# Outer products of a graph's adjacency in three bfloat16 parts, with one multiplication of the weights on GpSimd

### What does this kernel compute?

```python
def gin_layer(x, src, dst, ew, w1, b1, w2, b2):
    msg = x[src] * ew[:, None]
    agg = jax.ops.segment_sum(msg, dst, num_segments=x.shape[0])
    h = agg + x
    h = jax.nn.relu(h @ w1 + b1)
    return h @ w2 + b2
...
h = jnp.maximum(_layernorm(x, axis=-1), 0.0)
x = x + gin(h, edge_index, edge_weight, ...)      # three gin_layer calls, relu between
h = jnp.maximum(_layernorm(x, axis=-1), 0.0)
x = x + gat(h, edge_index, node_vec, ...)         # three attention layers
```

### What does the change do?

Each edge weight is split into three bfloat16 parts that add up to the float32 weight exactly; a one-hot is exact in bfloat16 already. The two one-hots of a group are written by one `tensor_tensor` each for all 16 destinations, in bfloat16, and the narrow one is multiplied by each of the three parts: parts 0 and 1 on VectorE, part 2 on GpSimd (`third_parts`). TensorE does three bfloat16 products per destination, summed in PSUM, instead of one float32 product. Sources and weight parts are kept twice side by side (`twice`), so that the innermost step of each operand is 1 over two elements. One set of semaphores is used for two signals that came at different times (`turns_known`), which makes room for the two new ones.

```diff
-        lane_i, lane = sb("lane_i", [P, P], I32), sb("lane", [P, P])
+        lane_i, lane = sb("lane_i", [P, P], I32), sb("lane", [P, P], BF16)
...
+        hi_two, lo_two = ([sb(f"{n}{u}", [P, P, 2], BF16) for u in range(3)] for n in ("hi_two", "lo_two"))
+        w_two = [[sb(f"w_two{u}_{k}", [P, P, 2], BF16) for k in range(WEIGHT_PARTS)] for u in range(3)]
...
+        def pairs(ap):
+            return ap.rearrange("p q (h e) -> p q h e", e=2)
+
+        def lanes(width):
+            return lane[:, 0:width].rearrange("p (h e) -> p h e", e=2).unsqueeze(1).to_broadcast([P, GROUP_DST, width // 2, 2])
+
+        def each(two, c, width):
+            return two[:, c * GROUP_DST:(c + 1) * GROUP_DST, :].unsqueeze(2).to_broadcast([P, GROUP_DST, width // 2, 2])
...
+            def third_parts(u):
+                for c in range(GROUPS):
+                    n = c % PART_RING
+                    take(pool, low_made)
+                    g.tensor_tensor(pairs(lo_w[n][WEIGHT_PARTS - 1]), pairs(lo_hot[n]), each(w_two[u][WEIGHT_PARTS - 1], c, PAIR * T), ALU.mult)\
+                        .then_inc(third_ready, 1)
...
             def fetch_pair(u):
                 fetch_edges(1 - u, edges_got)
+                third_parts(u)
...
                 take(pe, hot_ready[n])
+                take(pe, third_ready)
                 take(pe, part_free[n])
                 for q in range(GROUP_DST):
-                    last = t.matmul(part_ps[n][:, q, :], hi_hot[n][:, q, :], lo_hot[n][:, q, :], start=True, stop=True)
+                    for k in range(WEIGHT_PARTS):
+                        last = t.matmul(part_ps[n][:, q, :], hi_hot[n][:, q, :], lo_w[n][k][:, q, :], start=(k == 0), stop=(k == WEIGHT_PARTS - 1))
...
-                link(v.tensor_copy(src_w[u][:, :], w_ps))
+                link(v.tensor_copy(src_w[:, :], w_ps))
                 signal(turned_free)
...
+                link(v.tensor_copy(w_two[u][0][:, :, :], twice(src_w)))
...
+                link(v.tensor_tensor(src_w[:, :], src_w[:, :], w_two[u][0][:, :, 0], ALU.subtract))
+                v.tensor_copy(hi_two[u][:, :, :], twice(src_hi))
+                link(v.tensor_copy(w_two[u][1][:, :, :], twice(src_w)))
...
                 take(dve, hot_free[n])
-                for q in range(GROUP_DST):
-                    d = c * GROUP_DST + q
-                    v.tensor_scalar(hi_hot[n][:, q, :], lane[:, :], src_hi[u][:, d:d + 1], None, ALU.is_equal)
-                    last = v.tensor_scalar(lo_hot[n][:, q, :], lane[:, 0:PAIR * T], src_lo[u][:, d:d + 1], src_w[u][:, d:d + 1], ALU.is_equal, ALU.mult)
+                low = link.mark(v.tensor_tensor(pairs(lo_hot[n]), lanes(PAIR * T), each(lo_two[u], c, PAIR * T), ALU.is_equal))
+                link.wait(low)
+                signal(low_made)
+                v.tensor_tensor(pairs(hi_hot[n]), lanes(P), each(hi_two[u], c, P), ALU.is_equal)
+                for k in range(WEIGHT_PARTS - 1):
+                    last = v.tensor_tensor(pairs(lo_w[n][k]), pairs(lo_hot[n]), each(w_two[u][k], c, PAIR * T), ALU.mult)
                 last.then_inc(hot_ready[n], 1)
```

More of the change, by code:

```diff
@@ L68 @@
 PART_W = GROUP_DST * PAIR * T
+WEIGHT_PARTS = 3
 AGG_AT, MID_AT, TURN_AT, OUT_AT = 2, 3, 4, 5
@@ L245, in program @@
         edge_w = sb("edge_w", [P, PAIR, BLOCK])
-        src_hi, src_lo, src_w = ([sb(f"{n}{u}", [P, P]) for u in range(3)] for n in ("src_hi", "src_lo", "src_w"))
+        src_hi, src_lo, src_w = (sb(n, [P, P]) for n in ("src_hi", "src_lo", "src_w"))
+        hi_two, lo_two = ([sb(f"{n}{u}", [P, P, 2], BF16) for u in range(3)] for n in ("hi_two", "lo_two"))
+        w_two = [[sb(f"w_two{u}_{k}", [P, P, 2], BF16) for k in range(WEIGHT_PARTS)] for u in range(3)]
         at_more, left_more = sb("at_more", [P, PAIR]), sb("left_more", [P, PAIR])
@@ L249, in program @@
         mores_i = sb("mores_i", [P, PAIRS], I32)
-        hi_hot = [rows_all[:, n * GROUP_DST * P:(n + 1) * GROUP_DST * P].rearrange("p (q c) -> p q c", c=P) for n in range(PART_RING)]
-        lo_hot = [rows_all[:, PART_RING * GROUP_DST * P + n * PART_W:PART_RING * GROUP_DST * P + (n + 1) * PART_W]
+        hot_room = rows_all[:, :].bitcast(BF16)
+        hi_hot = [hot_room[:, n * GROUP_DST * P:(n + 1) * GROUP_DST * P].rearrange("p (q c) -> p q c", c=P) for n in range(PART_RING)]
+        lo_room = hot_room[:, PART_RING * GROUP_DST * P:]
+        lo_w = [[lo_room[:, (n * WEIGHT_PARTS + k) * PART_W:(n * WEIGHT_PARTS + k + 1) * PART_W].rearrange("p (q r) -> p q r", r=PAIR * T)
+                 for k in range(WEIGHT_PARTS)] for n in range(PART_RING)]
+        lo_hot = [lo_room[:, (PART_RING * WEIGHT_PARTS + n) * PART_W:(PART_RING * WEIGHT_PARTS + n + 1) * PART_W]
                   .rearrange("p (q r) -> p q r", r=PAIR * T) for n in range(PART_RING)]
@@ L296, in program @@
         dst_copied, count_zeroed, order_in, order_made = (sem(n) for n in ("dst_copied", "count_zeroed", "order_in", "order_made"))
-        order_known = {e: sem(f"order_known_{e}") for e in ("sp", "pool", "pe")}
+        turns_known = {e: sem(f"turns_known_{e}") for e in ("sp", "pool", "pe")}
         sort_free, edge_landed, key_ready_to_spread, key_spread = (
@@ L336, in program @@
         vec_stored, arg_landed, ell_done = sem("vec_stored"), sem("arg_landed"), sem("ell_done")
-        more_known = {e: sem(f"more_known_{e}") for e in ("pool", "pe")}
         edge_pick_ready, edges_got, more_got = sem("edge_pick_ready"), sem("edges_got"), sem("more_got")
@@ L342, in program @@
         more_made = sem("more_made")
+        low_made, third_ready = sem("low_made"), sem("third_ready")
         adj_made, own_ready = sem("adj_made"), sem("own_ready")
@@ L392, in _ @@
             sp.dma_start(cnt_d.rearrange("(a n) c -> a (n c)", a=1), zero_row).then_inc(count_zeroed, 16)
-            take(sp, order_known["sp"])
+            take(sp, turns_known["sp"])
             sort_tiles = sp.value_load(sort_i[0:1, 0:1], min_val=0, max_val=SORT_TILES)
@@ L509, in _ @@
             g.partition_all_reduce(unsorted[:, :], unsorted[:, :], P, R_MAX).then_inc(order_made, 1)
-            take(pool, order_known["pool"])
+            take(pool, turns_known["pool"])
             sort_tiles = pool.value_load(sort_i[0:1, 0:1], min_val=0, max_val=SORT_TILES)
@@ L546, in _ @@
             g.partition_all_reduce(deg_top[:, :], deg_top[:, :], P, R_MAX).then_inc(deg_maxed, 1)
-            take(pool, more_known["pool"])
+            take(pool, turns_known["pool"])
             more = pool.value_load(more_i[0:1, 0:1], min_val=0, max_val=BLOCKS)
@@ L554, in fetch_pair @@
                         fetch_edges(2, more_got)
+                        third_parts(2)
             fetch_pair(0)
@@ L816, in _ @@
             pe.wait_ge(ident_done, 1)
-            take(pe, order_known["pe"])
+            take(pe, turns_known["pe"])
             sort_tiles = pe.value_load(sort_i[0:1, 0:1], min_val=0, max_val=SORT_TILES)
@@ L891, in _ @@
             turn_edges(0)
-            take(pe, more_known["pe"])
+            take(pe, turns_known["pe"])
             more = pe.value_load(more_i[0:1, 0:1], min_val=0, max_val=BLOCKS)
@@ L1072, in _ @@
             signal(sort_free)
-            for e in order_known.values():
+            for e in turns_known.values():
                 signal(e)
@@ L1204, in _ @@
             link(v.tensor_scalar(mores_i[:, :], slot_f[:, 0:PAIRS], more_f[:, 0:1], None, ALU.mult))
-            for e in more_known.values():
+            for e in (turns_known["pool"], turns_known["pe"]):
                 signal(e)
@@ L1222, in weigh_edges, with twice @@
                 signal(edge_w_ready)
+            def twice(t):
+                return t[:, :].unsqueeze(2).to_broadcast([P, P, 2])
             def split_sources(u):
                 take(dve, edges_turned)
-                v.tensor_scalar(src_hi[u][:, :], src_ps, 1.0 / T, 0.5 / T - 0.5, ALU.mult, ALU.add)
-                v.tensor_scalar(src_lo[u][:, :], src_ps, half_off[:, 0:1], None, ALU.add)
-                link(v.tensor_copy(src_w[u][:, :], w_ps))
+                v.tensor_scalar(src_hi[:, :], src_ps, 1.0 / T, 0.5 / T - 0.5, ALU.mult, ALU.add)
+                v.tensor_scalar(src_lo[:, :], src_ps, half_off[:, 0:1], None, ALU.add)
+                link(v.tensor_copy(src_w[:, :], w_ps))
                 signal(turned_free)
-                link(v.tensor_scalar(src_hi[u][:, :], src_hi[u][:, :], ROUND, None, ALU.add))
-                link(v.tensor_scalar(src_hi[u][:, :], src_hi[u][:, :], -ROUND, None, ALU.add))
-                link(v.scalar_tensor_tensor(src_lo[u][:, :], src_hi[u][:, :], float(-T), src_lo[u][:, :], ALU.mult, ALU.add))
+                link(v.tensor_scalar(src_hi[:, :], src_hi[:, :], ROUND, None, ALU.add))
+                link(v.tensor_copy(w_two[u][0][:, :, :], twice(src_w)))
+                link(v.tensor_scalar(src_hi[:, :], src_hi[:, :], -ROUND, None, ALU.add))
+                link(v.tensor_tensor(src_w[:, :], src_w[:, :], w_two[u][0][:, :, 0], ALU.subtract))
```

(6 more changed lines are left out.)

### Where does the old version spend its time?

How to read it: one execution, slowest core, us unless ns; L and a number is a source line. 1 busy time by engine, 2 the same in 40 slices (tenths; PEclk the granted TensorE clock), 3 DMA queues, 4 the chain that set the end, 5 groups by cost and what they waited for, 6 DMA issues and landing times. The chain is left out here.

```text
span 5276.6 us, 62207 instructions
## 1 busy us (share of the span) xinstructions
PE 3273.3 (62%) x12140; PEld 2478.4 (47%) x12140; DVE 2710.8 (51%) x10052; ACT 595.9 (11%) x1968; POOL 2774.9 (53%) x2942
## 2 busy tenths in 40 slices
PE   1999999999826565555556665555666444444443
PEld 1888888865413443443444443333444333333333
DVE  5877778631244555555553555555552433333332
ACT  2111111130012000000003000000003000000001
POOL 2000000001136777777754777777773777777774
PEclk9866655699857777777778777777767555555555
DMA  2011111156404444444442444444441322222222
GB/s 64 33 52 54 56 56 49 51 217 198 192 21 96 108 109 108 108 109 109 108 85 66 108 109 108 109 108 109 108 106 28 57 57 56 56 57 56 56 56 24
DMA packets 246405, 451.23 MB, mean 86 GB/s; under 512 B 163277, under 2 KB 165075, under 8 KB 241470
## 3 DMA queue, kind: packets, MB, share of 16 engines
q0 software_dynamic: 122928, 318.15, 25.5%
q1 hardware_dynamic: 111150, 128.71, 7.3%
q10 hardware_dynamic: 12144, 2.18, 0.2%
HBM read 392.00 MB, written 57.21 MB: 85 GB/s over the span
## 5 line engine op out<-in xcount | busy, mean ns | idle before, releaser
L486 POOL DMA_INDIRECT rows_all<-gat_tab,ell x2664 | 2517.4, 945 | 822.3 <-issue 624.0
L989 PE MATMUL banks<-rows_all,ident 128*128 128x264 f32 (+1 forms) x5328 | 1797.5, 507 | 1560.0 <-PEq L117 1553.2
L989 PEld LDWEIGHTS banks<-rows_all,ident 128*128 128x128 f32 x5328 | 1299.8, 285 | 2057.3 <-issue 1871.6
L1539 DVE COPY lrel<-m_all 128x8 f32 x666 | 132.6, 199 | 1520.7 <-DMA rows_all<-gat_tab,ell 1196.8
L1564 DVE TENSOR_TENSOR rows_all<-rows_all,banks 128x1024 f32<-128x1024 f32 (+1 forms) x666 | 685.0, 1042 | 136.4 <-DVE ex_in L1552 136.4
L848 PE MATMUL banks<-rows_all 128*128 128x52 f32 x3328 | 667.8, 392 | 81.1 <-PEq L117 80.8
L848 PEld LDWEIGHTS banks<-rows_all 128*128 128x128 f32 x3328 | 656.2, 307 | 99.4 <-issue 97.8
L1239 DVE TENSOR_SCALAR rows_all<-lane,src_hi 128x128 f32<-128x128 f32 x1664 | 479.4, 288 | 152.9 <-DVEq L117 151.1
L1240 DVE TENSOR_SCALAR rows_all<-lane,src_lo,src_w 128x52 f32<-128x52 f32 x1664 | 518.2, 311 | 0.0
L779 ACT ACTIVATE banks<-ex_in 128x40 f32<-128x40 f32 x666 | 138.3, 208 | 3075.6 <-ACTq L117 3075.6
L486 POOL DMA_INDIRECT edges<-sw_d,edge_pick x28 | 27.1, 968 | 849.8 <-POOLq L117 837.9
(11 more groups left out here) (268 smaller groups left out, 2016.8 us busy)
## 6 DMA issues: line engine op xcount, KB each, us to landing
rows_all<-gat_tab,ell POOLq DMA_INDIRECT x2664
x_t<-adj_d SPq DMA_DIRECT2D x11, 3328.0 KB, 11.0
y_t<-adj_d SPq DMA_DIRECT2D x11, 3328.0 KB, 10.9
adj_d<-x_t SPq DMA_DIRECT2D x7, 3328.0 KB, 10.5
adj_d<-y_t SPq DMA_DIRECT2D x6, 3328.0 KB, 11.2
ell<-ell_d SPq DMA_DIRECT2D x666, 2.5 KB, 1.8
acc<-key_d SPq DMA_DIRECT2D x1, 1664.0 KB, 6.1
acc<-vec_d SPq DMA_DIRECT2D x1, 1664.0 KB, 18.8
```

The lines of the kernel that those rows point to most:

```text
L486: return g.indirect_dma_start(out=dst, out_offset=None, in_=table, in_offset=bass.IndirectOffsetOnAxis(ap=idx, axis=0))
L989: last = t.matmul(sum_ps[u % SUMS][:, 0:width], ident[:, :], rows[u][:, r * width:(r + 1) * width], start=(r == 0), stop=(r == SLOTS - 1))
```

### What were the times without the change?

| | |
|---|---|
| time, median of 3 runs (lowest to highest) | 5283.54 us (5278.24 to 5284.44) |
| span of the profiled execution | 5276.6 us |
| TensorE busy, whole span | 3273.3 us (62%), 12140 matmul records |
| VectorE busy, whole span | 2710.8 us (51%), 10052 instructions |
| GpSimd busy, whole span | 2774.9 us (53%), 2942 instructions |
| mean granted TensorE clock | 0.695 of full speed |
| first and last start of an outer product (line 848) | 120.6 and 1048.1 us |

### Faster or slower?

Change in run time: -4.9%.

The changed kernel takes 5023.64 us (median of 4 runs, 5017.79 to 5024.98) against 5283.07 us of the kernel before on the same chip: a ratio of 0.9507, 95% interval 0.9494 to 0.9521, or 259 us less. The span of the profiled execution is 5022.8 us against 5276.6.

What follows compares the result with a forecast made beforehand. TensorE was taken to bound the adjacency stage, VectorE close behind. 16 us plus eight groups gave 38 to 58 us a pair, taken as 48; 13 x 23 = 300 us off 5283.5 gave 4985 us, range 4890 to 5110.

Steps and rivals of the forecast that it cites:

- Before the change TensorE carries the stage and VectorE is a close second: Adjacency stage, 934.4 us: TensorE busy 861.5 us and sets the pace, VectorE busy 724.6 us, 7.0 us a group.
- A pair's time after the change is the sum of TensorE's own work: 16 us and eight groups: Adjacency stage: 16 us of aggregation and small products plus eight groups at 2.8 to 5.3 us, 38 to 58 us a pair.
- A group of bfloat16 products takes 2.8 to 5.3 us, half the price of a float32 record each: TensorE, outer products: 48 bfloat16 records replace 32 float32 ones of 0.118 to 0.22 us, each estimated at half their cost.
- The slower ending forecast: TensorE: bfloat16 records bound by weight load cost 0.22 us, group 10.6 us, pair 101 us, kernel about 5675 us; chance 3%.
- VectorE's four operations take 5.2 us a group at the float32 rate, 2.6 us if 16-bit operands go twice as fast: VectorE: 32 small instructions become four of 832, 2048, 832 and 832 elements, at 1.14 ns an element in float32.
- The fast case: VectorE's four instructions a group: 16-bit operands of step 1 go twice as fast, 2.6 us instead of 5.2.
- GpSimd's product takes 2.5 us, up to 4 if VectorE holds it up, and hides behind the others: GpSimd's 832-element product in each group: perhaps 2.5 us, up to 4 if held up by VectorE, hidden behind the other engines.
- 48 us per pair, 38 to 58: Adjacency stage, 13 pairs: each falls from 70.9 us to 48 us, bounds 38 to 58, taking 300 us off.
- VectorE stalls behind the aggregation, and TensorE's clock may stay low: Adjacency stage: with a ring of two groups VectorE still stalls, and the clock may stay low; hence 48 us a pair.
- Nothing beyond the stage hides the gain: After the adjacency stage: its whole saving, 13 x 23 = 300 us, comes off the kernel's time.

### Why was the prediction right, and where its size came from?

The main cause of the 259 us: the outer-product stage was carried by TensorE's float32 products with VectorE's small instructions close behind, and the change relieves both at once. A kernel with only VectorE's batching (in float32) took 5194 us, 87 less than before, with TensorE busy for 839.5 of the stage's 863.5 us. One with only the bfloat16 products (three of a single weight part) took 5170 us, 110 less, with VectorE busy for 723.0 of 817.6. Both halves, with all weighted parts on VectorE, took 4926.7 us, 354 less. The changed kernel keeps 259 of that, because its product on GpSimd holds VectorE up: some 97 us of the possible gain are given back there.

Point by point:

- *Before the change TensorE carries the stage and VectorE is a close second.* Right; the two kernels with one half each show it.
- *A pair's time after the change is the sum of TensorE's own work: 16 us and eight groups.* This step failed. TensorE works 29.8 us of a pair's 50.3 (387.3 of 653.3 us over 13 pairs), below the 38 that the sum began with, and stands idle for the other 20.5. The forecast named VectorE's stall behind the aggregation but gave it no size. With the product on VectorE, TensorE is still idle for 14.9 of 43.9 us: VectorE's groups set the pace there too, 3.28 us for one, against 2.24 on TensorE.
- *A group of bfloat16 products takes 2.8 to 5.3 us, half the price of a float32 record each.* Too dear: 48 of them took 2.24 us at the lower level of the clock (granted 0.50, 1.2 GHz), 0.047 us each, and 1.38 us at the higher (granted 1.00, 2.4 GHz). The slower ending forecast, with a bfloat16 product as dear as a float32 record (0.22 us), did not come.
- *VectorE's four operations take 5.2 us a group at the float32 rate, 2.6 us if 16-bit operands go twice as fast.* The fast case holds nearly, while GpSimd is quiet: 1225 ns for 2048 elements in bfloat16 and 2285 in float32; 0.58 and 1.02 us for 832. The four together take 3.0 us. The Trainium skill, "VectorE: DVE Perf Modes", section "What auto-detection actually checks", gives two-source operations this doubled rate when every tensor is 16-bit with step 1; these numbers come near it, 1.9 and 1.7 times as fast.
- *GpSimd's product takes 2.5 us, up to 4 if VectorE holds it up, and hides behind the others.* This step failed, above all in the direction of the hold. The 2.5 us were met by luck: alone the product took 1.57 us, and 2.57 where it began beside VectorE's wide one-hot, which held it up for 1.0. The forecast saw this delay of GpSimd; the reverse is what costs. VectorE's next product grows from 0.58 to about 2 us while GpSimd's runs. Moving that product to VectorE brought 97 us; putting an unused one of the same size back on GpSimd cost 112 us. The Trainium skill, "SBUF — State Buffer", section "Who interferes with whom", says that a Vector instruction with two SBUF inputs contends with a GpSimd instruction that reads SBUF, and calls the ports that they share an exclusive lock. The trace agrees: GpSimd's 2.57 us is the 1.0 us that VectorE's wide one-hot still ran, plus the 1.57 it takes alone, and VectorE's stretch of 1.4 us is about what GpSimd still had to do. That it is these ports, and not something else that the two engines share, no run here shows.
- *48 us per pair, 38 to 58.* It was 50.3: from 128.24 to 781.52 us for 13 pairs. Products cheaper than forecast and waits that had no term in the sum nearly cancelled (29.8 us of work, 20.5 of idle time, of which the product on GpSimd accounts for about 6), so that the middle of a wide bound came out right is luck.
- *VectorE stalls behind the aggregation, and TensorE's clock may stay low.* Both seen: VectorE, two groups ahead, waits up to 8.8 us for a free buffer while TensorE is at the aggregation:

```profile
444.62 0.59 DVE L1275 TENSOR_TENSOR rows_all<-lane,lo_two 128x832 bf16<-128x832 bf16 x1 [8.78 <-DVEq L118]
```

  The stage's mean granted clock is 0.66 (before, 0.65). Around one aggregation of the changed kernel, the groups ahead of it run at 0.50, and so does its first part, from 430.2 to 433.0 us; the rest of it, from 433.2 to 442.9, runs at 1.00, and the group behind it too. It took 12.84 us, though TensorE had been idle between the groups ahead; before the change it took 12.06 and 13.38 with TensorE busy nearly throughout.
- *Nothing beyond the stage hides the gain.* Nearly: the aggregation behind the last pair starts 264 us earlier (786.93 against 1050.98), and the span is 254 us shorter. Some 7.5 us go between there and the embedding's first product (1271.59 against 1528.16, 256.6 us earlier), in the third GIN layer, where TensorE waits for other engines; why is open. The 264 us already contain another loss: the first outer product starts at 128.24 instead of 120.60, since GpSimd's first product waits 6.9 us for nothing that the profile shows. With the product on VectorE the first one starts at 120.41.

What was not tried: a deeper ring of buffers, so that VectorE need not stand still during the aggregation; and the product on GpSimd at another moment, when VectorE stands still anyway.

### What carries over to other kernels?

Where two engines carry a stage almost alike, relieving one buys little and relieving both buys more than the sum: here 87 and 110 us alone, 354 together. Before work is moved from VectorE to GpSimd, see whether both will read two operands from SBUF at the same moment, as they did here. GpSimd's time was then not free: to spare VectorE an instruction of 0.58 us, GpSimd's held its next one up for 1.4 us. An operation whose mean duration in the profile is twice that of its twin of the same size is the sign: look at its minimum, median and maximum, and at what ran beside it.

### What did the runs show of the hardware?

- A GpSimd tensor_tensor of 128 x 832 bfloat16 took 1.57 us alone, 1.9 ns per element; the same on VectorE took 0.58 us. Run together, GpSimd's took 2.57 us, and the one on VectorE that came up meanwhile 1.4 us more, as if each had waited for the other engine's instruction to end.
- GpSimd's first tensor_tensor in the kernel began 6.9 us after the engine's last work, both in the changed kernel and in the one with the unused product. Two records named MODIFY_POOL_CONFIG stand at the start of that gap in each. In the changed kernel the timeline, and the durations (min/median/max) of the first four products and the two records:

```profile
118.43 1.05 POOL L503 DMA_INDIRECT edges<-sw_d,edge_pick  x1 [0.30 <-issue]
126.37 3.11 POOL L565 TENSOR_TENSOR rows_all<-rows_all,w_two 128x832 bf16<-128x832 bf16 x2 [6.90 <-issue]
```

```profile
L565 POOL TENSOR_TENSOR rows_all<-rows_all,w_two x4: 1570/2071/2574, 126.4 to 135.8; 128x832 bf16<-128x832 bf16 x4
L565 POOLq MODIFY_POOL_CONFIG  x2: 32/32/32, 119.6 to 119.6; - x2
```

  The Trainium skill, "GPSIMD Engine Reference", section "Instruction dispatch", says that the first call to a freshly loaded GpSimd kernel pays for loading it, about 6 us; that would fit the 6.9 us, and no run here shows the load itself.
- A bfloat16 product of 52 columns with its own 128-column weight load took 0.047 us in a run of 48 at a granted clock of 0.50 and 0.029 us at 1.00, where a float32 record of the same shape took 0.22 and 0.118 us.
